# Chunked delta-rule attention and routed experts: products of the running inverse issued one slot behind the squarings

**Trace summary.** How to read it: one execution, slowest core, us unless ns; L and a number is a source line. 1 busy time by engine, 2 the same in 40 slices (tenths; PEclk the granted TensorE clock), 3 DMA queues, 4 the chain that set the end, 5 groups by cost and what they waited for, 6 DMA issues and landing times.

```text
span 1269.4 us, 27725 instructions; the slowest of 8 cores (1235.4 to 1269.4 us)
## 1 busy us (share of the span) xinstructions
PE 1043.7 (82%) x7792; PEld 596.5 (47%) x7792; DVE 816.6 (64%) x1929; ACT 447.0 (35%) x893; POOL 544.5 (43%) x481
## 2 busy tenths in 40 slices
PE   2758777777787777774389999899999999989997
PEld 1545555555555555662244344344444445444443
DVE  2787888888888888667324546447364564736556
ACT  2536555656666656563143021020201202021120
POOL 5776766667776677852463011110111110111104
PEclk9879999999999999887699999899899999989999
DMA  9756222122222221515677989869969688995955
GB/s 166 202 71 132 77 76 76 47 71 62 76 76 77 76 69 60 101 51 108 151 204 168 116 102 112 113 84 127 130 86 124 89 125 115 129 134 65 132 108 233
DMA packets 94614, 137.15 MB, mean 108 GB/s; under 512 B 7945, under 2 KB 74313, under 8 KB 94354
## 3 DMA queue, kind: packets, MB, share of 16 engines
q0 software_dynamic: 78064, 94.73, 49.8%
q1 hardware_dynamic: 16418, 40.65, 10.3%
HBM read 181.42 MB, written 26.89 MB: 164 GB/s over the span
## 4 chain that ended last, share of the span: by engine, by line
PE 50%; DVE 16%; DMA 14%; issue 7%; DVEq 5%; ACT 3%; POOL 3%; another core or an unknown queue 1%; ACTq 1%; POOLq 0%
PE bank L596 21%; DMA w<-we 13%; PE bank L623 8%; PE bank L381 6%; DVEq L817 3%; ACT arena L632 3%; PE bank L606 2%; DVE arena L816 2%; POOL w L1059 2%; PE bank L356 2%; DVE arena L758 2%; PE bank L339 2%; PE bank L364 2%; DVE arena L745 2%; PE bank L372 1%
## 5 line engine op out<-in xcount | busy, mean ns | idle before, releaser
L596 PE MATMUL bank<-w,arena 128*128 x1216 | 298.1, 391 | 13.4 <-ACT arena L632 12.2
L623 PE MATMUL bank<-w,arena 128*128 x1216 | 270.2, 379 | 2.1 <-issue 2.1
L948 DVE TENSOR_SCALAR arena<-bank,arena 128x128 bf16<-128x128 bf16 x608 | 130.7, 277 | 219.2 <-PE bank L606 193.3
L738 ACT CAST arena<-bank 128x512 bf16<-128x512 f32 x152 | 89.1, 586 | 484.8 <-PE bank L596 482.8
L958 DVE TENSOR_TENSOR arena<-bank,arena 128x512 f32<-128x512 f32 x304 | 209.8, 692 | 69.3 <-PE bank L623 68.6
L632 ACT CAST arena<-bank 128x512 bf16<-128x512 f32 (+4 forms) x416 | 206.2, 571 | 46.6 <-PE bank L339 43.5
L623 PEld LDWEIGHTS bank<-w,arena 128*128 128x128 bf16 x1216 | 115.7, 98 | 144.3 <-issue 11.7
L596 PEld LDWEIGHTS bank<-w,arena 128*128 128x128 bf16 x1216 | 116.2, 100 | 131.9 <-issue 29.2
L1054 POOL TENSOR_TENSOR arena<-arena 128x1024 bf16<-128x1024 bf16 x80 | 162.4, 2046 | 0.0
L780 DVE TENSOR_TENSOR arena<-bank,arena 128x512 bf16<-128x512 f32 (+1 forms) x192 | 113.6, 607 | 70.3 <-PE bank L356 65.0
L1065 POOL DMA_DIRECT2D w<-we x64 | 47.7, 782 | 216.3 <-PE bank L623 215.0
(11 more groups left out here) (160 smaller groups left out, 1249.3 us busy)
## 6 DMA issues: line engine op xcount, KB each, us to landing
w<-we POOLq DMA_DIRECT2D x128, 512.0 KB, 20.0
arena<-x SPq DMA_DIRECT2D x32, 512.0 KB, 5.8
x_s<-arena SPq DMA_DIRECT2D x16, 512.0 KB, 3.4
xr_s<-arena SPq DMA_DIRECT2D x16, 260.0 KB, 2.1
arena<-xr_s SPq DMA_DIRECT2D x16, 260.0 KB, 2.8
x2n_s<-arena SPq DMA_DIRECT2D x16, 256.0 KB, 2.0
w<-wwT POOLq DMA_DIRECT2D x8, 256.0 KB, 12.6
w<-woT POOLq DMA_DIRECT2D x8, 256.0 KB, 11.6
```

Source lines behind the costliest of these rows:

```text
L596: m = e.matmul(pk[b][:, :], xsT[:, k, s * 128:(s + 1) * 128], w1[k][:, bass.ds(x, 512)], start=(k == 0), stop=(k == KC - 1))
L623: m = e.matmul(pk[b][:, :], h1T[:, s, f], w2[2 * f + half][:, bass.ds(x, 512)], start=(f == 0 and g > 0), stop=(f == 3))
L738: e.copy(h1[:, s % 2], pk[b]).then_inc(emptied[b], 1)
L948: m = v.tensor_scalar(h1T[:, s, f], pkb[b][:, f * 128:(f + 1) * 128], b1c[:, g % 2, f, s:s + 1], 0.0, ALU.add, ALU.max)
```

**Timings so far.**

| | us |
|---|---|
| time before, median of 3 (range) | 1276.17 (1267.09 to 1283.84) |
| profiled execution, its own time | 1270.97 |
| its span, slowest of 8 cores (fastest) | 1269.4 (1235.4) |
| TensorE busy | 1043.7 (82%) |
| VectorE busy | 816.6 (64%) |
| GpSimd busy | 544.5 (43%) |
| ScalarE busy | 447.0 (35%) |

**Reference program.**

```python
x = x + attn(layernorm(x))          # 8 heads of 128, here in 16 chunks of 128 tokens
x = x + experts(layernorm(x))       # 4 experts of 1024 -> 4096 -> 1024, the top one per token

# attn, per head and chunk; dec is the running sum of the decay
M = tril(wk_beta @ wk.T * exp(dec_i - dec_j), -1)
A = inverse(I + M)
v_new = A @ v - A @ (wk_beta * exp(dec)) @ S
o = (rk * exp(dec)) @ S + tril(rk @ wk.T * exp(dec_i - dec_j)) @ v_new
S = S * exp(dec_last) + (wk * exp(dec_last - dec)).T @ v_new
attn = layernorm_x + (o * gate) @ W_out.T
```

**Change tried.** The product that extends the inverse is taken out of `pe_square` into `pe_inverse` and issued one slot later, beside the squaring of the next step; the last one, k = 7, moves into slot 1 of the next iteration. The stages of the state move a slot later as well: `WT` from slot 1 to 2, `U` from 2 to 3, `B` from 3 to 4, `OT` from 3 and 4 to 4 and 5, `OP` from 5 and 6 to 6 and 7. `Q` has three buffers, since a power is still read while the next but one is written. VectorE's queue follows the new order; `dve_norm_sums` moves from slot 4 to 2 and `dve_norm` from slot 5 to 3 of VectorE's queue, ahead of the Gram tiles.

The causal mask is no longer multiplied in by GpSimd over 2048 columns: TensorE adds -30000 above the diagonal to the exponent (`pe_decay`), ScalarE writes the exponential into `EM[:, :, 1]`, and GpSimd subtracts it from the identity over 1024 columns for the other half. On GpSimd this work and the scalings `qe` and `ken` now come ahead of the copy of the state and the residual `xre`. The load of the mask moves to another queue, the memset of `onesb` behind the attention stage, and ScalarE begins the expert stage on a later semaphore.

```diff
-    c["c_mask"] = np.concatenate([-(i[:, None] < i[None, :]).astype(np.float32),
-                                  (i[:, None] <= i[None, :]).astype(np.float32)], axis=1)
+    c["c_masked"] = np.where(i[:, None] > i[None, :], np.float32(-30000.0), np.float32(0.0))
...
-        Qk = take(2 * 1024, BF16).rearrange("p (b h i) -> p b h i", b=2, h=H)
+        Qk = take(3 * 1024, BF16).rearrange("p (b h i) -> p b h i", b=3, h=H)
...
-            if k >= 2:
-                if k == 2:
-                    e.wait_ge(g_r1, n + 1)
-                else:
-                    e.wait_ge(*is_out("R", n, k - 1, g))
-                b, j = place("n", "R", n, k, g)
-                e.wait_ge(emptied[b], j)
-                for i, h in enumerate(hs):
-                    m = e.matmul(pk[b][0:w, i * 128 + low:(i + 1) * 128], Q(h)[:, 0:w], R(h)[:, low:],
-                                 start=True, stop=True)
-                m.then_inc(filled[b], 1)
+        def pe_inverse(e, n, k, g):
+            w, low = kept(k - 1), 128 - kept(k - 1)
+
+            def R(h):
+                return R1[:, h] if k == 2 else Rk[:, n % 2, h]
+            e.wait_ge(*is_out("Q", n, k - 1, g))
+            if k == 2:
+                e.wait_ge(g_r1, n + 1)
+            else:
+                e.wait_ge(*is_out("R", n, k - 1, g))
+            b, j = place("n", "R", n, k, g)
+            e.wait_ge(emptied[b], j)
+            for i in range(4):
+                h = 4 * g + i
+                m = e.matmul(pk[b][0:w, i * 128 + low:(i + 1) * 128], Qk[:, (k - 1) % 3, h, 0:w], R(h)[:, low:],
+                             start=True, stop=True)
+            m.then_inc(filled[b], 1)
...
+        def pe_decay(e, n, g):
+            b, j = place("s", "E", n, g)
+            e.wait_ge(emptied[b], j)
+            e.matmul(pk[b][:, :], after, dtE[:, 4 * g:4 * g + 4].rearrange("p h i -> p (h i)"), start=True, stop=False)
+            e.matmul(flat(b), identb, masked[:, None].broadcast_to([128, 4, 128]),
+                     start=False, stop=True).then_inc(filled[b], 1)
+
...
                 if okd:
-                    e.wait_ge(g_ken, d + 1)
-                    e.wait_ge(*is_out("R", d, 7, 0))
-                    pe_state(e, "WT", d, 0, lambda h: ken[:, dp, h * 128:(h + 1) * 128], lambda h: Rk[:, dp, h])
-                    e.wait_ge(*is_out("R", d, 7, 1))
-                    pe_state(e, "WT", d, 1, lambda h: ken[:, dp, h * 128:(h + 1) * 128], lambda h: Rk[:, dp, h])
+                    pe_inverse(e, d, 7, 0)
+                    pe_inverse(e, d, 7, 1)
                 if okn:
                     pe_square(e, n, 1, 1)
                 if okb:
                     if b_ == 0:
-                        e.wait_ge(d_c, 16 * 7)
+                        e.wait_ge(d_c, 16 * 6)
                     e.wait_ge(g_dec, b_ + 1)
                     b, j = place("s", "DS", b_)
                     e.wait_ge(emptied[b], j)
@@ -422,20 +429,40 @@
                 if okn:
                     pe_square(e, n, 2, 0)
                 if okd:
+                    e.wait_ge(g_ken, d + 1)
+                    e.wait_ge(*is_out("R", d, 7, 0))
+                    pe_state(e, "WT", d, 0, lambda h: ken[:, dp, h * 128:(h + 1) * 128], lambda h: Rk[:, dp, h])
+                    e.wait_ge(*is_out("R", d, 7, 1))
+                    pe_state(e, "WT", d, 1, lambda h: ken[:, dp, h * 128:(h + 1) * 128], lambda h: Rk[:, dp, h])
+                if okn:
+                    pe_square(e, n, 2, 1)
+
+                if okn:
+                    pe_square(e, n, 3, 0)
+                    pe_inverse(e, n, 2, 0)
+                if okd:
                     e.wait_ge(*is_out("WT", d, 0))
                     if d:
                         e.wait_ge(g_sb, d)
                     pe_state(e, "U", d, 0, lambda h: Rk[:, dp, h], lambda h: vt[:, d % 3, h * 128:(h + 1) * 128],
                              lambda h: WT[:, h], lambda h: Sb[:, 1 - dp, h])
                 if okn:
-                    pe_square(e, n, 2, 1)
+                    pe_square(e, n, 3, 1)
+                    pe_inverse(e, n, 2, 1)
                 if okd:
                     e.wait_ge(*is_out("WT", d, 1))
                     pe_state(e, "U", d, 1, lambda h: Rk[:, dp, h], lambda h: vt[:, d % 3, h * 128:(h + 1) * 128],
                              lambda h: WT[:, h], lambda h: Sb[:, 1 - dp, h])
-
-                if okn:
-                    pe_square(e, n, 3, 0)
...
-                    act_out(e, Qk[:, k % 2, hs, 0:kept(k)], lambda b: flat(b)[:, :, 0:kept(k)], "Q", n, k, g)
+                    act_out(e, Qk[:, k % 3, hs, 0:kept(k)], lambda b: flat(b)[:, :, 0:kept(k)], "Q", n, k, g)
...
-                    e.activation(dtE[:, 0:4], flat(b), AF.Exp).then_inc(emptied[b], 1)
+                    e.activation(EM[:, 0:4, 1], flat(b), AF.Exp).then_inc(emptied[b], 1)
...
+                if a + 1 < NCH:
+                    dve_norm_sums(v, a + 1)
+
+                if okn:
+                    dve_r(v, n, 3, 0)
...
-                if a + 1 < NCH:
-                    dve_norm(v, a + 1)
+
+                if okn:
+                    dve_r(v, n, 5, 0)
+                if okb:
+                    v.wait_ge(g_em, b_ + 1)
+                    dve_gram(v, b_, 0)
+                    dve_gram(v, b_, 1)
                 if okd:
                     v.wait_ge(g_xres, d + 1)
                     if d:
@@ -914,13 +945,7 @@
                         v.wait_ge(a_x2n, d)
                     dve_x2(v, d, 0)
                 if okn:
-                    dve_r(v, n, 6)
-                if okb:
-                    v.wait_ge(g_em, b_ + 1)
-                    dve_gram(v, b_, 0)
-                    dve_gram(v, b_, 1)
-                if okd:
-                    dve_x2(v, d, 1)
+                    dve_r(v, n, 5, 1)
                 if okb:
                     dve_gram(v, b_, 2)
                     dve_gram(v, b_, 3)
...
+                if okb:
+                    e.wait_ge(*is_out("E", b_, 0))
+                    e.wait_ge(*is_out("E", b_, 1))
+
+                    e.tensor_tensor(EM[:, :, 0], identb[:, None].broadcast_to([128, H, 128]), EM[:, :, 1],
+                                    ALU.subtract).then_inc(g_em, 1)
+                    pool_by_head(e, qe, x[:, 0:1024], s[:, 16:24]).then_inc(g_qe, 1)
+                    pool_by_head(e, ken[:, bp], xs[:, 0:1024], s[:, 24:32]).then_inc(g_ken, 1)
                 if okd:
                     e.wait_ge(*is_out("B", d, 0))
                     e.wait_ge(*is_out("B", d, 1))
@@ -1127,12 +1167,6 @@
                     e.tensor_scalar(xre[:, d % 2], xre[:, d % 2], sta[:, d, 1:2], sta[:, d, 2:3],
                                     ALU.mult, ALU.add).then_inc(g_xres, 1)
                 if okb:
-                    e.wait_ge(*is_out("E", b_, 0))
-                    e.wait_ge(*is_out("E", b_, 1))
-                    e.tensor_tensor(EM, dtE[:, :, None].broadcast_to([128, H, 2, 128]),
-                                    mask[:, None].broadcast_to([128, H, 2, 128]), ALU.mult).then_inc(g_em, 1)
-                    pool_by_head(e, qe, x[:, 0:1024], s[:, 16:24]).then_inc(g_qe, 1)
-                    pool_by_head(e, ken[:, bp], xs[:, 0:1024], s[:, 24:32]).then_inc(g_ken, 1)
                     for hp in range(4):
                         e.wait_ge(*is_out("GA", b_, hp))
                     e.tensor_tensor(R1, PA[:, bp, :, 0], identb[:, None].broadcast_to([128, H, 128]),
```

More of the change, by code:

```diff
@@ L95, in build_nc @@
         wo = [w2[4 + k // 2][:, k % 2 * 1024:k % 2 * 1024 + 1024] for k in range(8)]
-        ABYTES = 147200 - 416
+        ABYTES = 147264
         arena = st.enter_context(nc.sbuf_tensor("arena", [128, ABYTES // 4], F32)).ap()
@@ L131, in build_nc @@
         pos[0] = base
+        onesb = take(128, BF16)
         mx, eq = take(NCH), take3(NCH, 4)
@@ L150, in build_nc @@
         upto, after, ones = take(128), take(128), take(128)
-        mask = take3(2, 128)
+        masked = take(128, BF16)
         wr = take3(4, 1024)
@@ L197, in build_nc @@
         iota = take(128)
-        beforeb, onesb = take(128, BF16), take(128, BF16)
+        beforeb = take(128, BF16)
         be_f = take(160)
@@ L256, in prog_sync @@
             e.dma_start(up20, dr["c_up20"]).then_inc(d_up, 16)
-            for t, n in ((bias24, "bias24"), (nexpa, "alg"), (upto, "c_upto"), (after, "c_after"), (ones, "c_ones"),
-                         (mask.rearrange("p a i -> p (a i)"), "c_mask"), (br, "brR")):
+            for t, n in ((bias24, "bias24"), (nexpa, "alg"), (upto, "c_upto"), (after, "c_after"), (ones, "c_ones"), (br, "brR")):
                 e.dma_start(t, dr[n]).then_inc(d_c, 16)
@@ L317, in pe_square @@
             hs = range(4 * g, 4 * g + 4)
-            w, low = kept(k - 1), 128 - kept(k - 1)
+            w = kept(k - 1)
             if k == 1:
@@ L327, in Q @@
             def Q(h):
-                return Q0[:, h] if k == 1 else Qk[:, p, h]
-            def R(h):
-                return R1[:, h] if k == 2 else Rk[:, n % 2, h]
```

(128 more changed lines are left out.)

2 lines of the change are left out of this document (removed).

**Outcome.** The edit cost 4.7% of the run time.

The kernel with the change takes 1329.12 us (median, 1310.46 to 1399.36); the kernel before, measured again beside it, 1267.09 us. The ratio is 1.0473, with a 95% interval of 1.0418 to 1.0528: slower, where 1237 us was forecast. (The times at the top of these ranges belong to runs in which one die's clock was lowered; ratios leave such runs out.)

A forecast was written before the change was run, and what follows sets the result against it. In-order engines waiting for each other, none full, bound the attention stage's 16 iterations of 34.2 us. Saving 16 x 2.5 = 40 us, less about 1 for a longer last iteration, took 1276 to about 1237 us, 8 in 10 between 1207 and 1272.

The forecast's parts named there:

- The normalisation moves ahead, so the Gram tiles are taken earlier: Attention stage: taking Gram tiles earlier attacks TensorE's wait for VectorE's first Gram multiplications, 23.2 us in 210, 3.8 an iteration.
- VectorE's work is unchanged: Attention iteration: VectorE keeps the same work, so the floor is about 34.2 - 4.4 = 29.8 us.
- The masking pass: GpSimd's causal masking in the attention stage: 3.81 us halves to about 1.9.
- The two masking matmuls: Added on TensorE in the attention stage: 0.8 us at most, at 417 ns for a matmul as wide.
- The rival named: VectorE stalls 4 us an iteration for GpSimd's x2 residual between Gram tiles: loss of 1.5, 1300 us; any slowdown 0.09.
- VectorE's waits for inverse products: Attention stage: 16.3 us in 210 us, to shrink because each inverse product is issued a slot after its squaring.
- the sum, of which over half was to go: VectorE's waits for inverse and wide products, 4.4 us an iteration; a bit over half, 2.5 us, was to go.

**Why the prediction was wrong.**

The main cause of the outcome: the change puts the small normalisation steps on VectorE, behind the router's logits, ahead of the addition of step 4 to the inverse, which TensorE's next inverse product needs, and beside a run of GpSimd passes over 1024 columns. Five of these small steps, four with two SBUF operands and one `tensor_scalar` on 16 columns, then each last until the GpSimd pass beside them ends, and TensorE waits 7.5 us an iteration, which grows from 34.2 to 37.2 us. With the normalisation steps alone put back the kernel took 1266.36 us, 0.9961 of before (0.9914 to 1.0008), for 1.0473 with the move.

- "The normalisation moves ahead, so the Gram tiles are taken earlier" was the step that failed. The prediction saw that TensorE waited 3.8 us an iteration behind those steps, and took a move up the queue for a removal. That wait did go, from 23.2 to 3.6 us in 210 us. But VectorE's queue is in order: ahead of the Gram tiles meant ahead of the addition of step 4, and TensorE's next inverse product waits for that addition. The wait came back there as 7.5 us an iteration. The prediction also misread the line of this wait: L799 is not the multiplication of the Gram tiles (L792) but the addition of the residual to the output product, which stood right behind the normalisation and empties the PSUM bank that the third Gram product takes.
- "VectorE's work is unchanged" failed as well. The same instructions do not take the same time. Five steps (two of the logits, three of the normalisation) that take 1.03 us together beside a nearly idle GpSimd took 3.58 us before the change, where GpSimd held two of them, and 6.55 us after it. With five GpSimd passes cut to one column and both queues left as changed, they took 1.03 us, the wait fell from 7.5 to 2.3 us, and the kernel ran at 0.9699 of before (0.9610 to 0.9788). All in all VectorE was busy only 88.08 us for 85.16 in three iterations, 1.0 us more in each, since other steps came free: an iteration's three router dots fell from 4.7 to 3.7 us and a gate step from 1.32 to 0.17. So it counts above all which held steps stand ahead of a result that TensorE needs.
- Place alone is not the cause. With logits and normalisation moved behind the last Gram tile, the wait for the addition was gone, but the steps met GpSimd's next run of passes, the block took 8.4 us there, TensorE waited 6.2 us for a later tile, and the kernel stayed at 1.0278 (1.0206 to 1.0349). Holds alone, with the normalisation in its old place, cost about as much: two GpSimd passes added in an idle gap beside it raised the ratio from 0.9961 to 1.0246. In these runs the loss needs both: small steps beside passes, and something TensorE needs behind them.
- The masking pass was forecast at half of 3.81 us, about 1.9; it took 2.63 us on the mean. The two masking matmuls were put at 0.8 us at most; they are 0.38 us each. Both are too small to decide.
- The rival named, VectorE waiting for GpSimd's residual between the Gram tiles, did not come after the change: VectorE's wait there was for TensorE's wide product. It came, with 2.5 us an iteration, only where the small steps were moved behind the last Gram tile.
- What was right: VectorE's waits for inverse products fell, from 16.3 to 6.7 us in 210 us. But the forecast counted them together with the waits for wide products (those with a weight matrix), and these rose from 10.8 to 22.2 us, so that the sum, of which over half was to go, is 28.9 us for 27.1. With the normalisation back where it stood, an iteration takes 33.85 us for 34.22, a gain of 0.4 where 2.5 was forecast: TensorE still waits 2.9 us behind the two held logits steps (1.59 and 1.77 us). Even with the passes cut the gain is 34.2 - 32.3 = 1.9 us.
- Five microseconds are lost ahead of the first Gram product (41.3 us for 36.2). The small normalisation steps of a chunk, 35.5 to 40.0 us, now stand ahead of the copy of the keys that this product needs, which starts at 39.9 us for 35.0; with them put back the product stands at 36.5 us. The prediction had no such term.
- TensorE's new order and its clock are not the cause. The granted clock fell to the lower of the chip's two levels, 1.2 GHz (0.50, from 444.5 to 454.7 us in the iteration shown), while TensorE stood idle in the long wait, from 442.3 to 449.8 us, and was back at 2.4 GHz (1.00) from 454.9 us on; over three iterations it was 0.86 on the mean, for 0.95 before. TensorE's busy time is the same, 79.57 us in three iterations for 79.91. From the end of the wait to the next squaring TensorE took 5.2 us, and 4.7 us with the normalisation put back, where the lower level lasted 3.4 us for 10.2; by this estimate the clock made about half a microsecond of the 3.0 us that an iteration grew. With TensorE's program unchanged, the time went back to that of before, or below it, once VectorE's steps were short or out of the way.

The page "SBUF — State Buffer" of the Trainium skill, in "Who interferes with whom", says that VectorE and GpSimd share a pair of SBUF ports under an exclusive lock, that a VectorE instruction with two SBUF inputs contends with a GpSimd one that reads SBUF, and that the one that starts first has the ports for its whole length while the other blocks. The trace agrees: with two GpSimd passes added, the two-input steps last 1.74 and 1.71 us beside passes of 1.89 us, the reciprocal between them, with one input, 0.15 us.

Open: the remaining difference of some 12 us between the medians (62 us) and the attention stage (50 us), and why the gain without holds is 1.9 us and not more.

**What to carry to other kernels.**

Before moving a small step of VectorE, look at what GpSimd does at that time: a chain of dependent small steps can pay the rest of a GpSimd pass for each, as five steps of 0.2 us cost 6.55 us here. Place such chains where GpSimd waits anyway, or put them behind whatever TensorE needs next, and look at both together. A step that waits at the head of an in-order queue is not removed by moving it up: ask which result now stands behind it, and who waits for that.

**What the runs showed of the hardware.**

Holds depend on the form of the step. Beside GpSimd passes of 1.0 to 2.9 us, on VectorE `scalar_tensor_tensor` on 3 columns (1.77 us for 0.22), `tensor_tensor` on 16 (1.74 for 0.18) and `tensor_scalar` on 16 columns (1.32 for 0.23) were held; `tensor_scalar` on one column (0.14 us), the reciprocal (0.15 us) and the aggregate of the norm sums (0.37 us) took no longer beside a pass than with GpSimd's passes cut to one column (0.15, 0.15 and 0.37 us). The chain after the change does not slip through once: after each held step GpSimd's next pass has begun, and the next of the five waits again. It works the other way too: a GpSimd step on 8 columns, 0.20 us elsewhere, took 1.22 us (428.62 to 429.84) beside a router dot of VectorE of 1.22 us (428.56 to 429.78) after the change.
